# A fused layer's prologue laid out anew: values and logits in one matmul, late Q and K between the first tiles, idle matmuls in front

## The chip, the cores and the metric

One core of a Trainium2 chip runs the whole program. Its engines are TensorE (PE in the profile's rows; its weight loads are PEld), VectorE (DVE), ScalarE (ACT), GpSimd (POOL) and SyncE (SP), which here only starts transfers. The metric is the device time of one execution in microseconds; the kernel before has a median of 1243.9 over three runs. Lower is better.

## What is computed

One transformer layer over 2048 tokens of width 128. The input is normalized, and three things are added up: the input, an attention over the normalized input, and a mixture of experts over it.

```python
xn = layernorm(x)                                  # (2048, 128)
Q, K, V = xn @ Wq.T + bq, xn @ Wk.T + bk, xn @ Wv.T + bv   # 16 heads of 8
scores = einsum('bhqd,bhkd->bhqk', Q, K) / sqrt(8)
attn = softmax(scores, axis=1)                     # over the 16 heads
attention = einsum('bhqk,bhkd->bhqd', attn, V) @ Wo.T + bo

scores_e = sigmoid(xn @ gate_w.T + lb_bias)        # 8 experts
topw, topi = top_k(scores_e, 2); topw = topw / (sum(topw) + 1e-8)
for e in range(8):
    sel = (topi == e).any(-1)
    wmean = sum(topw * (topi == e)) / max(count(topi == e), 1)
    out += where(sel, silu(xn @ gw[e].T) * (xn @ uw[e].T) @ dw[e].T * wmean, 0)
out += silu(xn @ gs.T) * (xn @ us.T) @ ds.T        # shared expert
result = x + attention + out
```

The softmax runs over the heads, not over the keys, and the weight of an expert is a mean over all tokens that chose it.

## The kernel before, in words

The program has a prologue, a loop of 256 steps (one for each 128x128 block of queries and keys: 4 blocks of 512 queries, 16 key tiles, 4 query tiles) and a short end. Each engine has its own program, written out by hand; engines wait for each other through semaphores, and the order of an engine's instructions is the order of its program. Only the prologue is changed. It has these parts, with the lines of the profile.

- **Constants and zeros.** GpSimd writes the identity `ident` (L430), its negative in bf16 `neg_ident` (L432), and two patterns, `sel_pat` and `far_pat` (L439), with affine selects; then small constants, and it zeroes half of `v_pad` (L447). VectorE zeroes the other half (L684).
- **Layer norm.** The tokens come in four chunks of 512, which are sixteen tiles of 128. VectorE takes statistics (L703, L706), adds epsilon (L708), ScalarE takes the square root (L533), VectorE refines the reciprocal (L711 to L715) and normalizes (L717), eight tiles at a time. TensorE transposes the normalized tiles (L897), ScalarE copies them to `xnT` (L539).
- **Projections.** TensorE projects K and Q (L910; an f32 matmul of 512 columns is two instructions in the rows), logits (L926) and values (L917) from `xnT`. VectorE scatters the values into `v_pad` with their bias (L728) and adds the logits' bias (L741).
- **Parts.** K and Q are split into three bf16 parts each: ScalarE adds the bias (L546) and makes part 0 (L549), GpSimd the first remainder (L454), ScalarE part 1 (L556), GpSimd part 2 (L463). SyncE writes the parts to memory chunk by chunk (L342) and stages them, repeated, for the loop (L356, L364), with the values (L369). GpSimd also adds the output bias to x (L469).
- **Routing.** VectorE picks the two best experts of each token (L745 to L766, all small steps that wait for one another), TensorE transposes the choice (L987), ScalarE copies it to `selT` (L560).
- **Tiles of the experts.** Twenty tiles (`TILES`) of 512 tokens by 128 hidden rows: four of the shared expert, then sixteen of the experts, two experts to a tile. For each, TensorE makes the gate (L970), for the sixteen adds minus 2^40 where a token did not choose the expert (L975, from `selT` and `far_pat`), then makes up (L980); ScalarE takes silu (L582), VectorE multiplies (L779). Gates and ups rotate over three banks each of PSUM, which has eight of 512 columns.
- **Mean weights.** Between tiles VectorE computes the routing weights (L793 to L800) and sums them over the tokens (L803, L805), TensorE sums over partitions behind tile 7 (L995), and after two more steps (L809 to L815, L1001) ScalarE folds the mean weights into the down projection (L594).

The down projection itself runs inside the first steps of the loop (L954). The loop's TensorE begins with L1010.

Of the kernel before, what the change touches and what calls it, by code (L numbers as in the profile page):

```python
# [7 lines left out]
ALU = mybir.AluOpType  # L8
# [5 lines left out]
P = 128  # L14
S = 2048
# [26 lines left out]
FAR = float(2 ** 40)  # L42

# [8 lines left out]
def layer_kernel(nc, x_in, w_in, down_in, cols_in, rows_in, out):  # L52
    with ExitStack() as ctx:
# [42 lines left out]
        far_pat = sb("far_pat", [E, E, I], BF16)  # L96
        selT = sb("selT", [E, S], BF16)
# [8 lines left out]
        v_st = sb("v_st", [P, 2, H, 32])  # L106
        k_st = sb("k_st", [ROWS, 2, H, P], BF16)
# [17 lines left out]
        hid_late = ex[:, 6:8, :].rearrange("p c (t n) -> p c t n", n=512)  # L125

# [19 lines left out]
        s_cst = sem("constants_begun")  # L146
        s_vz = sem("v_pad_zeroed")
# [17 lines left out]
        s_lg = sem("logits_ready")  # L165
# [49 lines left out]
        CONSTS = 7 + E  # L215
# [68 lines left out]
        QK_BANK = {(0, 0): 2, (0, 1): 3, (1, 0): 4, (1, 1): 5, (2, 0): 6, (2, 1): 2, (3, 0): 3, (3, 1): 4}  # L284
        V_BANK = (5, 6, 0, 1)
        LOGITS, SELT, SMALL = 7, 7, 6
        GATE_BANK, UP_BANK = (2, 3, 0), (5, 4, 1)
# [4 lines left out]
        TILES = [(c, SHARED) for c in range(4)] + [(c, p) for c in range(4) for p in range(SHARED)]  # L292


        SUMS, MEANS, SPREAD, FOLD = 7, 7, 9, 12
# [31 lines left out]
        def _(sp):  # L327
# [70 lines left out]
            sp.wait_ge(s_vs, 16)  # L398
# [25 lines left out]
        def _(pool):  # L424
# [14 lines left out]
            pool.affine_select(out=far_pat[:, :, :], in_=far_pat[:, :, :], compare_op=ALU.not_equal,  # L439
                               fill=-FAR, base=0, pattern=[[-1, E], [0, I]], channel_multiplier=1  # L440
                               ).then_inc(s_const, 1)
# [15 lines left out]
            def last_parts(c):  # L457

                for n, parts in enumerate((k_parts, q_parts)):
# [5 lines left out]

            remainders(0)
            pool.wait_ge(s_xn, 4)
            pool.wait_ge(s_rows, 16)
            pool.tensor_tensor(x_sb[:, :, :], x_sb[:, :, :],  # L469
                               rows_sb[:, D:2 * D].unsqueeze(1).broadcast_to([P, TT, D]), ALU.add  # L470
                               ).then_inc(s_xbo, 1)
# [5 lines left out]
            for c in range(1, 4):  # L477
                last_parts(c)

# [45 lines left out]
        def _(act):  # L525
# [15 lines left out]
            def first_parts(c):  # L541

                for n, (f, parts, col) in enumerate(((kf, k_parts, 1), (qf, q_parts, 0))):
                    sl = slice(512 * c, 512 * c + 512)
                    act.wait_ge(s_qk, 2 * c + n + 1)
                    act.activation(f[:, sl], bank[QK_BANK[c, n]], ACT.Identity, bias=cols_sb[:, col:col + 1]  # L546
                                   ).then_inc(s_qkf, 1)
                    act.wait_ge(s_qkf, 2 * c + n + 1)
                    act.copy(parts[:, 0, sl], f[:, sl]).then_inc(s_p0, 1)  # L549
# [8 lines left out]
            def selection(c):  # L558

                act.copy(selT[:, 512 * c:512 * c + 512], bank[SELT][32 * c:32 * c + E]).then_inc(s_selc, 1)  # L560

# [6 lines left out]
            first_parts(0)  # L568
            transposed(2)
            transposed(3)  # L570
            second_part(0)
            second_part(1)
            act.wait_ge(s_lb, 1)
            act.activation(rt[:, 1], rt[:, 0], ACT.Exp, scale=-1.0).then_inc(s_le, 1)
            for c in range(1, 4):
                first_parts(c)
            act.preload_act_table_set("silu_and_others")

            for n, (c, p) in enumerate(TILES):
                act.wait_ge(s_gate, n + 1)  # L580
                wait(act, s_g2, n - 1)
                act.activation(silu[:, n % 2, :], bank[GATE_BANK[n % 3]], ACT.Silu).then_inc(s_silu, 1)  # L582
                if n == 0:
# [610 lines left out]
```

## Time and profile before

| | |
|---|---|
| median of three runs | 1243.9 us (1243.08 to 1245.72) |
| the profiled execution, and its span | 1244.65 us, 1242.8 us |
| busy share of the span: TensorE, VectorE, GpSimd, ScalarE | 98%, 95%, 92%, 70% |
| the chain that ended last, by engine | TensorE 92%, VectorE 5%, ScalarE 2%, issue 1% |
| the first matmul of the main loop (L1010) starts | 74.75 us |

The span runs from the first to the last instruction of the profiled execution; the execution's own time has 1.85 us more. Times within the span are in microseconds from its start. A row of the timeline merges neighbouring instructions of the same kind: start, duration until the last of them ends, engine, line, operation, output and inputs, shape, count, and in brackets the idle time before it with what ended it.

### The profile page before, as it was taken

How to read it: one execution, taken by the hardware profiler on the slowest of the kernel's cores; microseconds unless marked ns; L12 is line 12 of the kernel's file. 1: busy time of each engine (PE TensorE's matmuls, PEld its weight loads, DVE VectorE, ACT ScalarE, POOL GpSimd, SP SyncE). 2: the span in 40 equal slices, each digit the busy share in tenths (PEclk: the TensorE clock that was granted, in tenths of full speed). 3: DMA queues.
4: the chain of work that ended last, by engine and by line, in shares of the span. 5: the costliest groups of instructions: out<-in, count | busy, mean ns of one | idle time of the engine just before them, and what ended most of it. 6: DMA issues, size and time to landing. Idle time of an engine off the chain costs nothing.

```text
span 1242.8 us, 38957 instructions
## 1 busy us (share of the span) xinstructions
PE 1213.2 (98%) x15776; PEld 786.7 (63%) x15776; DVE 1180.3 (95%) x648; ACT 864.7 (70%) x1975; POOL 1145.0 (92%) x809
## 2 busy tenths in 40 slices
PE   6999999999999999999998999999999999999997
PEld 4367666666666666666665666666666666666665
DVE  8446999999999999999998999999999999999998
ACT  5435777777777777777776777777777777777773
POOL 5437999999999999999998999999999999999997
PEclk9999999999999999999999999999999999999999
DMA  2510000100010111001010100010011000100100
GB/s 79 125 45 26 29 28 36 36 28 26 36 73 35 33 36 36 27 27 36 36 60 35 42 31 27 36 36 29 25 49 62 32 34 36 36 28 25 36 28 18
DMA packets 32996, 47.76 MB, mean 38 GB/s; under 512 B 14384, under 2 KB 18608, under 8 KB 32944
## 3 DMA queue, kind: packets, MB, share of 16 engines
q1 hardware_dynamic: 32512, 46.60, 10.9%
q8 instruction: 40, 0.66, 0.2%
q10 hardware_dynamic: 432, 0.40, 0.1%
q14 instruction: 12, 0.10, 0.0%
HBM read 26.03 MB, written 4.19 MB: 24 GB/s over the span
## 4 chain that ended last, share of the span: by engine, by line
PE 92%; DVE 5%; ACT 2%; issue 1%; DMA 0%; SPq 0%; DVEq 0%; ACTq 0%
PE context_bank L1068 25%; PE scores L1010 22%; PE normalizers L1080 22%; PE scores L1040 17%; DVE mx L820 2%; PE scores L980 2%; PE context_bank L954 1%; PE scores L970 1%; DVE ex L828 1%; DVE ex L836 1%; PE scores L910 1%; ACT ex L646 0%; PE scores L975 0%; ACT ex L643 0%; DMA x_sb<-x 0%
## 5 line engine op out<-in xcount | busy, mean ns | idle before, releaser
L506 POOL TENSOR_TENSOR xnT<-ex 128x1024 f32<-128x1024 f32 x256 | 618.7, 2417 | 54.4 <-ACT ex L649 54.4
L820 DVE TENSOR_REDUCE mx<-scores 128x128 bf16<-128x2048 f32 x256 | 584.4, 2283 | 20.7 <-PE scores L1010 20.5
L828 DVE TENSOR_TENSOR ex<-ex,normalizers 128x2048 f32<-128x2048 f32 x250 | 569.2, 2277 | 3.0 <-ACT normalizers L612 2.5
L1068 PE MATMUL context_bank<-ex,v_st 128*32 128x128 f32 x8192 | 378.2, 282 | 4.4 <-DVE ex L836 3.9
L511 POOL TENSOR_TENSOR w_sb<-xnT 128x512 f32<-128x512 f32 x256 | 327.5, 1279 | 20.1
L1010 PE MATMUL scores<-q_st,k_st 72*128 72x128 bf16 x4096 | 325.8, 221 | 3.5 <-ACT ex L643 2.5
L1010 PEld LDWEIGHTS scores<-q_st,k_st 72*128 72x128 bf16 x4096 | 231.9, 98 | 114.2 <-issue 91.7
L1080 PE MATMUL normalizers<-w_sb,ident 128*128 128x128 f32 x2048 | 295.2, 287 | 1.4 <-POOL w_sb L511 0.6
L1068 PEld LDWEIGHTS context_bank<-ex,v_st 128*32 128x32 f32 x8192 | 178.4, 108 | 166.0 <-issue 108.8
L1080 PEld LDWEIGHTS normalizers<-w_sb,ident 128*128 128x128 f32 x2048 | 247.8, 191 | 55.8 <-issue 37.3
L1040 PE MATMUL scores<-mx,neg_ident 128*128 128x512 bf16 x1024 | 265.2, 381 | 5.3 <-issue 3.2
L649 ACT ACTIVATE ex<-scores 128x1024 f32<-128x1024 f32 x256 | 264.1, 1032 | 0.2 <-PE scores L1040 0.2
L602 ACT ACTIVATE neg_z<-normalizers 128x128 f32<-128x128 f32 x256 | 71.0, 277 | 204.1 <-PE normalizers L1080 199.9
L643 ACT ACTIVATE ex<-scores 128x512 f32<-128x512 f32 x256 | 152.8, 597 | 42.6 <-PE scores L1040 20.7
L646 ACT ACTIVATE ex<-scores 128x512 f32<-128x512 f32 x256 | 151.7, 592 | 0.0
L1040 PEld LDWEIGHTS scores<-mx,neg_ident 128*128 128x128 bf16 x1024 | 82.0, 97 | 71.6 <-issue 3.9
L607 ACT ACTIVATE newton<-newton,two 128x256 f32<-128x256 f32 x126 | 64.1, 509 | 72.8 <-POOL newton L484 72.7
L491 POOL TENSOR_TENSOR rr<-newton,r 128x256 f32<-128x256 f32 x126 | 91.5, 726 | 0.0
L484 POOL TENSOR_TENSOR newton<-neg_z,r 128x256 f32<-128x256 f32 x126 | 91.5, 726 | 0.0
L619 ACT ACTIVATE r<-ln_z 128x128 f32<-128x128 f32 x252 | 78.1, 310 | 7.9
L617 ACT ACTIVATE ln_z<-neg_z 128x128 f32<-128x128 f32 x252 | 77.2, 306 | 0.1
L612 ACT COPY normalizers<-rr 128x128 f32<-128x128 f32 x250 | 68.2, 273 | 0.0
(119 smaller groups left out, 296.8 us busy)
## 6 DMA issues: line engine op xcount, KB each, us to landing
k_st<-k_parts SPq DMA_DIRECT2D x64, 288.0 KB
v_st<-v_pad SPq DMA_DIRECT2D x64, 256.0 KB, 2.4
q_st<-q_parts SPq DMA_DIRECT2D x48, 96.0 KB
k_parts<-ex SPq DMA_DIRECT2D x12, 128.0 KB, 2.3
q_parts<-ex SPq DMA_DIRECT2D x12, 128.0 KB, 2.4
x_sb<-x SPq DMA_DIRECT2D x4, 256.0 KB, 5.2
out<-hid SPq DMA_DIRECT2D x3, 256.0 KB, 2.6
w_sb<-w SPq DMA_DIRECT2D x1, 640.0 KB, 3.9
```

The source lines that it names most:

```text
L484: pool.tensor_tensor(newton[:, :], pair_of(neg_z, k), pair_of(r0, k), ALU.mult).then_inc(s_nw, 1)
L506: pool.tensor_tensor(sum2[:, j % 2, :], e[:, 0:1024], e[:, 1024:2048], ALU.add).then_inc(s_pair, 1)
L511: pool.tensor_tensor(sum4[:, j % 2, :], sum2[:, j % 2, 0:512], sum2[:, j % 2, 512:1024], ALU.add).then_inc(s_quad, 1)
L643: act.activation(e[:, 1024:1536], bank[bank_of(2, par)], ACT.Exp, scale=SCALE).then_inc(s_e2, 1)
L646: act.activation(e[:, 1536:2048], bank[bank_of(3, par)], ACT.Exp, scale=SCALE).then_inc(s_e3, 1)
L649: act.activation(e[:, 0:1024], own_heads(par), ACT.Exp, scale=SCALE).then_inc(s_e01, 1)
L820: dve.tensor_reduce(mx[:, par, :], all_heads(par), AX.X, ALU.max).then_inc(s_m, 1)
L828: dve.tensor_tensor(e, e, r, ALU.mult).then_inc(s_p, 1)
L1010: ins = pe.matmul(dst[:, P * i:P * i + P], k_st[:, (k // QS) % 2, 4 * g + i, :], q_st[:, k % QS, 4 * g + i, :], start=(i == 0), stop=True, ...
L1040: return pe.matmul(bank[bank_of(g, par)].rearrange("p (h n) -> p h n", n=P), neg_ident[:, :], m, start=False, stop=True, skip_group_check= ...
L1068: ins = pe.matmul(ps_c[32 * jj:32 * jj + 32, P * s:P * s + P], v_st[:, (k // QS) % 2, h, :], ex[:, k % EBUF, P * h:P * h + P], start=False ...
L1080: ins = pe.matmul(z_of(k), ident[:, :], sum4[:, k % 2, P * h:P * h + P], start=(h == 0), stop=(h == 3))
```

## The change

- **Constants.** `far_pat` is 128 partitions wide and holds its pattern in each quadrant of 32 partitions; four affine selects, each waiting for the one before, fill it ahead of the zeroing of `v_pad`. `selT` has the choice of chunk c in rows 32c to 32c+7, and one copy of 128x512 makes it, instead of four of 8x512.
- **Idle matmuls.** TensorE begins with 20 matmuls of 512 columns on `neg_ident`, whose result nobody reads.
- **Values and logits** come from one matmul per tile with 136 columns, in six groups of 3, 3, 2, 3, 3 and 2 tiles, with a bank of PSUM each. VectorE adds the logits' bias for each group; the scatters of all groups stand ahead of the selection.
- **Q and K.** Those of chunks 0 and 1 stay ahead of the tiles, those of chunks 2 and 3 go between the shared tiles 1, 2 and 3, and their biases between the first silu on ScalarE. The transposes of chunks 2 and 3 come behind K and Q of chunk 1.
- **Tiles.** Banks of the first six tiles are listed by hand; silu 0 and 1 write into `v_st`, and the first four silu have no wait for VectorE's products; chunk 3's tiles come before chunk 2's; the selection is transposed behind the gate of tile 3; the routing sums move from tile 7 to 9, the spreading of the means from 9 to 12, the folding from 12 to 14.
- **GpSimd.** The first remainders wait until all tiles are normalized; adding the output bias to x moves behind the last parts.
- **SyncE** waits for the second product (`s_g2` at 2) ahead of every staged tile of values.

```diff
+WARM = 20
-        far_pat = sb("far_pat", [E, E, I], BF16)
-        selT = sb("selT", [E, S], BF16)
+        far_pat = sb("far_pat", [P, E, I], BF16)
+        selT = sb("selT", [P, 512], BF16)
...
+        QK_BANK = {(0, 0): 2, (0, 1): 3, (1, 0): 7, (1, 1): 2, (2, 0): 2, (2, 1): 3, (3, 0): 6, (3, 1): 2}
+        VL_TILES = ((0, 3), (3, 6), (6, 8), (8, 11), (11, 14), (14, 16))
+        VL_BANK = (4, 5, 6, 3, 0, 1)
+        SELT, SMALL = 3, 6
+        GATE_BANK = [4, 6, 0, 4, 3, 0] + [(2, 3, 0)[n % 3] for n in range(6, 20)]
+        UP_BANK = [5, 7, 1, 5, 2, 1] + [(5, 4, 1)[n % 3] for n in range(6, 20)]
...
+        TILES = [(c, SHARED) for c in range(4)] + [(c, p) for c in (0, 1, 3, 2) for p in range(SHARED)]
+        SUMS, MEANS, SPREAD, FOLD = 9, 9, 12, 14
...
             def stage_v(kt, i2):
+                sp.wait_ge(s_g2, 2)
...
+            for c in range(4):
+                wait(pool, s_far, c)
+                pool.affine_select(out=far_pat[:, :, :], in_=far_pat[:, :, :], compare_op=ALU.not_equal,
+                                   fill=-FAR, base=-32 * c, pattern=[[-1, E], [0, I]], channel_multiplier=1
+                                   ).then_inc(s_far, 1)
...
+            pool.wait_ge(s_xn, 4)
             remainders(0)
-            pool.wait_ge(s_xn, 4)
-            pool.wait_ge(s_rows, 16)
-            pool.tensor_tensor(x_sb[:, :, :], x_sb[:, :, :],
...
             for c in range(1, 4):
                 last_parts(c)
+            pool.wait_ge(s_rows, 16)
+            pool.tensor_tensor(x_sb[:, :, :], x_sb[:, :, :],
...
             act.wait_ge(s_wa, 32)
-            first_parts(0)
+            first_part(0)
+            first_part(1)
             transposed(2)
             transposed(3)
-            second_part(0)
-            second_part(1)
-            act.wait_ge(s_lb, 1)
+            first_part(2)
+            act.wait_ge(s_lb, len(VL_TILES))
             act.activation(rt[:, 1], rt[:, 0], ACT.Exp, scale=-1.0).then_inc(s_le, 1)
-            for c in range(1, 4):
-                first_parts(c)
+            first_part(3)
             act.preload_act_table_set("silu_and_others")
             for n, (c, p) in enumerate(TILES):
...
+                if n < 2:
+                    first_part(4 + n)
+                if n == 2:
+                    second_part(0)
+                    second_part(1)
+                    first_part(6)
                     act.wait_ge(s_selT, 1)
-                    for cc in range(4):
-                        selection(cc)
+                    act.copy(selT[:, :], bank[SELT]).then_inc(s_selc, 1)
+                if n == 3:
+                    first_part(7)
+                if 4 <= n < 7:
+                    second_part(2 * n - 6)
+                    second_part(2 * n - 5)
...
+            for g in range(3):
+                logits(g)
+                scatter_values(g)
+            for g in range(3, 6):
+                logits(g)
+            for g in range(3, 6):
+                scatter_values(g)
...
+            pe.wait_ge(s_const, 2)
+            for _ in range(WARM):
+                pe.matmul(ps_z[:, :], neg_ident[:, :], neg_ident[:, :].unsqueeze(1).broadcast_to([P, 4, P]),
+                          start=True, stop=True, skip_group_check=True)
...
             transposes(0)
             transposes(1)
             pe.wait_ge(s_wa, 32)
+            pe.wait_ge(s_xnT, 1)
             project_qk(0)
-            logits(0)
-            logits(1)
-            project_v(0)
-            project_v(1)
+            project_qk(1)
+            pe.wait_ge(s_xnT, 2)
+            for g in range(3):
+                project_vl(g)
+            project_qk(2)
+            pe.wait_ge(s_qkf, 1)
+            project_qk(3)
             transposes(2)
             transposes(3)
...
+            pe.wait_ge(s_xnT, 3)
+            pe.wait_ge(s_qkf, 2)
+            project_vl(3)
+            pe.wait_ge(s_xnT, 4)
+            project_vl(4)
+            project_vl(5)
...
+                if n == 1:
+                    pe.wait_ge(s_qkf, 4)
+                    project_qk(4)
+                    pe.wait_ge(s_vs, 16)
+                    project_qk(5)
+                if n == 2:
+                    pe.wait_ge(s_silu, 2)
+                    project_qk(6)
+                    pe.wait_ge(s_qkf, 5)
+                    project_qk(7)
```

Here `first_part(i)` is bias and part 0 of K (even i) or Q (odd i) of chunk i // 2, `second_part(i)` its part 1, `project_qk(i)` its matmul, and `project_vl(g)` the values and logits of group g. Tile 4, the first with a selection, waits for `s_selc` ahead of its gate, since its bank is the one that held the transposed choice.

## Rows read from the trace of the kernel before

**Rows 1.** Timeline of TensorE: logits, shared and gated tiles, sums, loop.
```profile
20.14 1.95 PE L926 MATMUL context_bank<-w_sb,xnT 128*128 128x8 f32 x16
...
34.68 1.02 PE L970 MATMUL scores<-xnT,w_sb 128*128 128x512 f32 x2
...
36.39 1.02 PE L970 MATMUL scores<-xnT,w_sb 128*128 128x512 f32 x2
37.35 0.39 PE L975 MATMUL scores<-selT,far_pat 8*128 8x512 bf16 x1
...
38.62 1.02 PE L970 MATMUL scores<-xnT,w_sb 128*128 128x512 f32 x2
...
46.52 0.24 PE L995 MATMUL normalizers<-ones_col,route_sums 128*8 128x1 f32 x4 [1.04 <-DVE route_sums L805]
...
74.75 1.64 PE L1010 MATMUL scores<-q_st,k_st 72*128 72x128 bf16 x24
```

**Rows 2.** Chain that ended last, by time: start, duration, what.
```profile
10.59 2.05 PE scores L897 x8
12.64 2.83 PE scores L910 x4
...
45.81 0.37 DVE route_sums L803
```

**Rows 3.** Timeline of GpSimd: selects, zeroing, bias on x, last parts.
```profile
2.25 0.29 POOL L430 TENSOR_SCALAR_AFFINE_SELECT ident<-ident 128x128 f32<-128x128 f32 x1 [0.24 <-POOL far_pat L428]
...
3.37 0.65 POOL L439 TENSOR_SCALAR_AFFINE_SELECT far_pat<-far_pat 8x512 bf16<-8x512 bf16 x1
...
4.44 3.50 POOL L447 MEMSET v_pad<- 128x4096 f32 x1
...
19.43 4.53 POOL L469 TENSOR_TENSOR x_sb<-x_sb,rows_sb 128x2048 f32<-128x2048 f32 x1 [0.16 <-DVE xn L717]
...
37.91 6.79 POOL L463 TENSOR_TENSOR ex<-ex 128x512 bf16<-128x512 f32 x6
```

**Rows 4.** Timeline of VectorE: layer norm, first scatters, first routing step.
```profile
7.62 0.35 DVE L708 TENSOR_SCALAR ln_t<-mv 128x8 f32<-128x8 f32 x1
...
9.33 2.14 DVE L717 TENSOR_SCALAR xn<-x_sb,mv,ln_t 128x128 f32<-128x128 f32 x8
...
13.73 0.17 DVE L708 TENSOR_SCALAR ln_t<-mv 128x8 f32<-128x8 f32 x1
...
15.26 4.09 DVE L717 TENSOR_SCALAR xn<-x_sb,mv,ln_t 128x128 f32<-128x128 f32 x8
19.27 0.87 DVE L728 TENSOR_TENSOR v_pad<-scores,rows_sb 128x128 f32<-128x128 f32 x4
...
22.80 1.24 DVE L745 TENSOR_SCALAR rt<-rt 128x128 f32<-128x128 f32 x1 [0.38 <-ACT rt L574]
```

**Rows 5.** Timeline of TensorE in the loop: L1040 at its first and a later step.
```profile
78.51 1.03 PE L1040 MATMUL scores<-mx,neg_ident 128*128 128x512 bf16 x4
...
656.53 1.03 PE L1040 MATMUL scores<-mx,neg_ident 128*128 128x512 bf16 x2 [3.23 <-issue]
```

**Rows 6.** Timeline of ScalarE: table load, bias of K and of Q.
```profile
14.16 1.28 ACT L566 ACT_TABLE_LOAD   x1
15.46 0.69 ACT L546 ACTIVATE ex<-scores,cols_sb 128x512 f32<-128x512 f32 x1
...
16.70 0.68 ACT L546 ACTIVATE ex<-scores,cols_sb 128x512 f32<-128x512 f32 x1
```

**Rows 7.** Timeline of VectorE: the first step of the routing weights.
```profile
39.09 1.14 DVE L793 SCALAR_TENSOR_TENSOR rs<-rs 128x16 f32<-128x16 f32 x1
```

**Rows 8.** Timeline of SyncE's queue: last parts written, first values staged.
```profile
47.62 1.70 SPq L342 DMA_DIRECT2D q_parts<-ex  x3
...
60.14 3.21 SPq L369 DMA_DIRECT2D v_st<-v_pad  x1
```

**Rows 9.** Stretches: length, busy time of PE, PEld, DVE, ACT, POOL; clock, DMA.
```profile
656.30:659.70 3.40, 3.17 (x20) 1.40 (x20) 0.00 (x0) 2.11 (x3) 0.06 (x1) 0.50 0.12 48
```

More of the change, by code:

```diff
@@ L125, in layer_kernel, with silu_of @@
         hid_late = ex[:, 6:8, :].rearrange("p c (t n) -> p c t n", n=512)
+        def silu_of(n):
+            return silu_first[:, n, :] if n < 2 else silu[:, n % 2, :]
         def hid_of(c, p):
@@ L213, in layer_kernel @@
         s_out = sem("output_written")
-        CONSTS = 7 + E
+        CONSTS = 6 + E
         def wait(eng, s, value):
@@ L539, in transposed, with first_part @@
                 act.copy(xnT[:, 512 * c:512 * c + 512], bank[c % 2]).then_inc(s_xnT, 1)
[L541 to L549, printed above, removed]
+            def first_part(i):
+                c, n = i // 2, i % 2
+                f, parts, col = ((kf, k_parts, 1), (qf, q_parts, 0))[n]
+                sl = slice(512 * c, 512 * c + 512)
+                act.wait_ge(s_qk, i + 1)
+                act.activation(f[:, sl], bank[QK_BANK[c, n]], ACT.Identity, bias=cols_sb[:, col:col + 1]
+                               ).then_inc(s_qkf, 1)
+                act.wait_ge(s_qkf, i + 1)
+                act.copy(parts[:, 0, sl], f[:, sl]).then_inc(s_p0, 1)
             def second_part(i):
@@ L720, in _, with logits, scatter_values @@
                         ins.then_inc(s_xn, 1)
-            def scatter_values(c):
-                dve.wait_ge(s_vp, c + 1)
-                src = bank[V_BANK[c]].rearrange("p (t j i d) -> p t j i d", t=4, j=4, i=4)
+            def logits(g):
+                t0, t1 = VL_TILES[g]
+                dve.wait_ge(s_vp, g + 1)
+                dve.tensor_tensor(rt[:, 0, t0:t1, :], values_and_logits(g)[:, :, D:D + E],
+                                  rows_sb[:, 2 * D:2 * D + E].unsqueeze(1).broadcast_to([P, t1 - t0, E]),
+                                  ALU.add).then_inc(s_lb, 1)
+            def scatter_values(g):
+                t0, t1 = VL_TILES[g]
+                src = values_and_logits(g)[:, :, 0:D].rearrange("p t (j i d) -> p t j i d", j=4, i=4)
                 bias = rows_sb[:, 0:D].rearrange("p (j i d) -> p j i d", j=4, i=4)
                 for i in range(4):
-                    dve.tensor_tensor(v_pad[:, 4 * c:4 * c + 4, :, i, DK * i:DK * i + DK],
+                    dve.tensor_tensor(v_pad[:, t0:t1, :, i, DK * i:DK * i + DK],
                                       src[:, :, :, i, :],
-                                      bias[:, :, i, :].unsqueeze(1).broadcast_to([P, 4, 4, DK]),
+                                      bias[:, :, i, :].unsqueeze(1).broadcast_to([P, t1 - t0, 4, DK]),
                                       ALU.add).then_inc(s_vs, 1)
@@ L734, in _ @@
             dve.wait_ge(s_vz, 2)
-            scatter_values(0)
-            scatter_values(1)
-            dve.wait_ge(s_lg, 1)
+            for g in range(3):
[5 more added lines that the diff above has]
+                scatter_values(g)
             dve.wait_ge(s_const, CONSTS)
-            logits = bank[LOGITS][:, 0:TT * E].rearrange("p (t e) -> p t e", e=E)
-            dve.tensor_tensor(rt[:, 0], logits,
-                              rows_sb[:, 2 * D:2 * D + E].unsqueeze(1).broadcast_to([P, TT, E]),
-                              ALU.add).then_inc(s_lb, 1)
             dve.wait_ge(s_le, 1)
@@ L778, in hidden @@
                 dve.wait_ge(s_um, n + 1)
-                dve.tensor_tensor(hid_of(c, p), silu[:, n % 2, :], bank[UP_BANK[n % 3]], ALU.mult
+                dve.tensor_tensor(hid_of(c, p), silu_of(n), bank[UP_BANK[n]], ALU.mult
                                   ).then_inc(s_g2, 1)
@@ L990, in _ @@
                     ins.then_inc(s_selT, 1)
+                up_bank_free(n)
+                pe.matmul(bank[UP_BANK[n]], w_sb[:, C_U + P * p:C_U + P * p + P], tok,
+                          start=True, stop=True).then_inc(s_um, 1)
+                if n == 1:
[8 more added lines that the diff above has]
+                    project_qk(7)
                 if n == SUMS:
```

127 lines of the change are left out of this document (54 added, 73 removed).

## The prediction

> **What bounds the kernel now.** The span is 1242.8 us, and the profiled execution took 1244.65 with what lies around it (the table). The change touches only what lies ahead of the main loop, whose first L1010 starts at 74.75 [rows 1], so what counts is how much earlier that instruction comes. I read the chain in order of time first [rows 2]; it shows the front in stretches. Up to 10.59 it is the load of x and VectorE's layer norm; TensorE waits. From 10.59 to 45.5 it is TensorE almost without a gap. Then comes a stop for the routing sums (L803), and from 46.7 TensorE again, 2.23 us for each gated tile, from one gate to the next [rows 1]. So a saving must start TensorE earlier, take work from it, or take a stop away; and whatever starts it later is paid in full.
>
> **GpSimd's front.** `far_pat` becomes 128 partitions wide and is filled by four chained affine selects instead of one. The 8x512 select took 0.65, the 128x128 ones 0.29 each [rows 3]. No row has 128x512: from below 0.65 (both shapes fit a cost by elements per partition: 0.25 between starts for 128, 0.62 for 512), from above four times 0.29, 1.17. I take 0.65, since ident's 128 partitions cost nothing extra. Each of the three new ones waits for the one before it; the hand-over lies between nothing (selects without a wait overlap) and the 0.24 of idle before ident [rows 3], and I take 0.2. So the zeroing of half of `v_pad`, 3.50 us from 4.44, starts 3 x 0.85 = 2.5 later, at 6.9, and ends at 10.4 (bounds 9.8 to 12.7).
>
> That is where I see the price of this change. The first L708 on VectorE began at 7.62 and took 0.35, to 7.97, just after that memset's end (4.44 + 3.50 = 7.94); the second one, with GpSimd idle, took 0.17 [rows 4]. The same hold is plain further on: L745 took 1.24, to 24.04, beside GpSimd's L469, which ended at 23.96, and the second eight L717, beside the first remainders, took 4.09 where the first eight took 2.14 [rows 3, 4]. So I let L708 end at 10.45 instead of 7.97: +2.5. ScalarE's square root waits for it, and behind it in VectorE's queue stand five small steps and the eight L717; the first four normalized tiles come at 12.95 instead of 10.45, TensorE's first transpose at 13.05 instead of 10.59.
>
> **TensorE up to the first gated tile.** Before, that tile's gate starts at 36.39, 25.8 after the first transpose. At the rate of the later rows this is 32 logits matmuls x 0.113 = 3.6 (sixteen L926 from 20.14 to 21.95 [rows 1]); 32 value matmuls, which load the same 128x128 weights, another 3.6; 16 transposes at that pace, 1.8; four shared tiles x 1.71 (34.68 to 36.39, four matmuls, 0.43 each [rows 1]) = 6.9; 16 halves of Q and K x 0.43 = 6.9; some 0.4 for the selection, which stays: 23.2. The rest is half speed at the start (the first four L910 took 2.83 on the chain for 1.71 later [rows 2]) and waits for copies.
>
> The change takes the logits matmuls out, -3.6. The value matmuls get 136 columns instead of 128: nothing from below (the weight load sets the pace), 0.43/512 x 8 = 0.007 each from above; I take 0.2 in all. Left: 19.8.
>
> The twenty idle matmuls are 128x512 bf16 like L1040, of which four took 1.03 at full speed and two 1.03 at half [rows 5]: 0.22 and 0.43 each between starts. They begin when neg_ident is done, at 2.9. Before, full speed came some 4 us after the first transpose (L910's 2.83 is 2.2 at half speed and 0.6 at full). If it comes so here, nine run slow and the last ends at 9.3; if it doesn't come, at 11.5. Either is ahead of 13.05. I let the speed last through the gap of 1.6 to 3.8 (rival 1).
>
> The walk: transposes 13.05 to 14.5, the second four waiting 0.5 for their L717; K and Q of chunk 0 to 16.2; eight tiles of values with logits at 0.24 to 18.1; K and Q of chunk 1 to 19.85 (Q's bank waits for ScalarE's first bias, 15.46 to 16.15 before, behind the second square root and a table load of 1.28 [rows 6], now to 18.65: just in time); transposes to 20.75; 0.4 for ScalarE, whose bias and part copy (1.24 for the two, 15.46 to 16.70 [rows 6]) stand twice ahead of the xnT copy; eight tiles of values to 23.05. Then four shared tiles, four K and Q, and the selection, 6.9 + 3.4 + 0.5 = 10.8: tile 4's gate could start at 33.85.
>
> **What must be ready by then.** VectorE: the last L717 are no longer held, since the remainders now wait for all of them (1.95 back; behind the remainders stand only the last parts, which wait for the selection anyway), so xn ends at 19.9. Six logits adds and 24 scatters, 0.2 each or less, follow as the values land; they read PSUM, and beside GpSimd's L469 four of them took 0.87 [rows 4]. The last add is at 23.35, the last scatter at 25.2. The selection chain starts there, 2.4 later than before, but takes 5.2 instead of 6.1, since x + bo no longer holds L745: it ends at 30.4, and TensorE asks at 32.5. ScalarE: exp, a part copy and the table load to 26.3, one silu, then from chunk 2's K at 27.5 three times bias and part copy (1.24), two silu, two second parts and the one selection copy, each of 128x512 like the bias and its 0.69 at most [rows 6], taken at 0.5 to 0.6 where the next overlaps: 33.95. Tile 4's gate waits for that copy, and everything on TensorE behind it: it starts at 34.0, **2.4 earlier** than 36.39. Selections from other row quadrants I price like L975, 0.39 alone [rows 1]: no row has them, and 0.1 more or less on each of twelve would be 1.2 either way.
>
> **The stop for the sums.** TensorE stood idle for 1.04 before L995 [rows 1], since VectorE's steps from L793 on were held, the first for 1.14, by GpSimd's last parts, which ran until 44.70 [rows 3, 7]. After, the same steps follow tiles 5 and 6, and the sums stand behind tile 9, which ends at 34.0 + 6 x 2.23 = 47.4. GpSimd's last parts now end at 47.2 (second part at 31.65, then fourteen tensor_tensor at 1.12 each, 6.79 for six [rows 3]), so each of six two-input steps may be held for as long as one of those: the first four from 39.25 to 42.6, the next three to 46.4, the sums at 47.75. A stop of 0.4 stays: **0.65 saved**.
>
> **Hidden.** K and Q parts leave 2.5 later: the last issue ends at 51.8 instead of 49.3, the first staged values at 65.9 instead of 63.4 [rows 8]; the loop begins at 71.7, so 5.8 are in hand. Chunk 2's tiles, now last, wait for the parts written (54); TensorE is there at 62. x + bo (4.53) runs at 47 to 52 and is wanted after the loop's start; without that cover it would cost its 4.53. The new wait ahead of each staged value tile has long been met; behind it stand only SP's next transfers.
>
> Sum: 2.4 + 0.65 = 3.05 off the span, 1239.75, or 1241.6 with the 1.85 around it; the median of 1243.9 is 0.75 under that execution, so **1240.9**.
>
> **Rivals.** 1. *The speed is lost again.* In the main loop TensorE stood idle for 3.23 ahead of 656.53, and the stretch from 656.3 to 659.7 was granted 0.50, the lower level of 1.2 GHz [rows 5, 9]. The gap of 1.6 to 3.8 straddles that. Then the stretch from the first transpose to the end of chunk 0's Q takes 4.9 as before (10.59 to 15.47 [rows 2]) instead of 3.15; with the second transposes' wait in both, some 1.5 is returned: **1242.4**. For it: that row. Against it: the gap may be the shorter one. The Trainium skill (TensorE: Matmul & The Clock Gate, HAM oscillation) says that a TensorE idle long enough between two bursts of matmuls is throttled again, so that the next burst starts cold; by that rule with the longer gap the warm-up buys nothing, and the trace at 656 agrees.
>
> 2. *L708 isn't held.* Its 0.35 could be a first-use cost. Then TensorE starts at 10.59 at full speed, tile 4's gate comes at 31.6, and the stop for the sums goes wholly: 4.8 + 1.0 = 5.8, **1238.1**. Against it: the end 0.03 behind the memset's. The Trainium skill (SBUF — State Buffer, Who interferes with whom) has a VectorE instruction in a two-port mode, which tensor_scalar can enter, wait out a whole GpSimd instruction that was issued first; by that rule it is held, and the 4.09 of the second L717 agrees.
>
> 3. *Slower.* The idle 3.23 at 653 was pure issue (no engine to wait for), with 3.4 us at half speed behind it [rows 5, 9], some 1.7 lost. The program ahead of the loop changes its length, so such a stop could come at a second jump. It decides if it comes at all, as 4.9 is more than 3.05: **1245.8**. Against it: the loops themselves are unchanged.
>
> **How the numbers follow.** Forecast 0.42, rival 1 0.28, rival 2 0.14, rival 3 0.06, the rest 0.10 (the selects at 1.17 each, which would hold L708 2.1 longer and leave 1.0; stops that I did not see). A measurement of this kernel can tell about 0.2%, 2.5 us, from no change; its three runs spread over 2.6. The forecast lies 0.5 beyond that line and counts as faster by two thirds, rival 1 mostly as the same, rival 2 as faster: faster 0.50, same 0.40, slower 0.10. The range goes from just under rival 2 to over rival 1: 1237.5 to 1243.7.
>
> **What would show it.** Right: the zeroing of `v_pad` on GpSimd ends near 10.4 and the first L708 with it; first transpose near 13.05; the first K matmul at 0.59; tile 4's gate near 34.0; a stop of under 0.7 at the sums; first L1010 of the loop near 71.7. Wrong: L708 at 0.35 or less beside the memset (rival 2), K matmuls near 1.2 (rival 1), ScalarE releasing tile 4's gate more than a microsecond late, or a loop longer than its 1168.

## The result and the profile after

The median went from 1244.61 us (16 runs, 1243.08 to 1246.81) to **1241.61** (16 runs, 1238.06 to 1244.10): ratio 0.9976 [0.9968, 0.9984], 3.0 us less. The profiled execution shows less of it: 1244.02, span 1242.2, which is 0.6 under the one before. It lies at the upper end of its sixteen runs, so its rows tell which steps happened in it, and the medians tell what the change is worth.

| from the profiled execution | before | after | change |
|---|---|---|---|
| first transpose on TensorE | 10.59 | 12.90 | +2.3 |
| gate of tile 4 | 36.39 | 35.50 | -0.9 |
| idle time ahead of the sums | 1.04 | none | -1.0 |
| first L1010 of the loop (now L1064) | 74.75 | 72.85 | -1.9 |
| from there to the end of the span | 1168.1 | 1169.4 | +1.3 |

Timeline of GpSimd after (start, duration, instructions), against [rows 3]: four selects, the zeroing of `v_pad`, the last parts, and the bias on x, now last.
```profile
3.37 3.06 POOL L459 TENSOR_SCALAR_AFFINE_SELECT far_pat<-far_pat 128x512 bf16<-128x512 bf16 x4
...
6.84 3.51 POOL L467 MEMSET v_pad<- 128x4096 f32 x1
...
42.29 6.87 POOL L483 TENSOR_TENSOR ex<-ex 128x512 bf16<-128x512 f32 x6
49.12 4.53 POOL L497 TENSOR_TENSOR x_sb<-x_sb,rows_sb 128x2048 f32<-128x2048 f32 x1
```

Timeline of VectorE after, against [rows 4, 7]. L729 is the old L706, L731 is the old L708, L740 the old L717, L776 the old L745, L822 to L829 the steps from L793 to L800.
```profile
6.91 0.64 DVE L729 BATCH_NORM_AGGREGATE mv<-stats 128x2 f32<-128x6 f32 x8
7.58 2.79 DVE L731 TENSOR_SCALAR ln_t<-mv 128x8 f32<-128x8 f32 x1
...
16.14 0.17 DVE L731 TENSOR_SCALAR ln_t<-mv 128x8 f32<-128x8 f32 x1
...
17.67 2.14 DVE L740 TENSOR_SCALAR xn<-x_sb,mv,ln_t 128x128 f32<-128x128 f32 x8
...
26.78 0.21 DVE L776 TENSOR_SCALAR rt<-rt 128x128 f32<-128x128 f32 x1
...
40.94 0.31 DVE L822 SCALAR_TENSOR_TENSOR rs<-rs 128x16 f32<-128x16 f32 x1
...
41.57 0.79 DVE L824 TENSOR_TENSOR rs<-rs 128x16 f32<-128x16 f32 x1
42.40 1.07 DVE L825 TENSOR_TENSOR rs<-rs 128x16 f32<-128x16 f32 x1
...
44.11 0.59 DVE L827 TENSOR_TENSOR rt<-rt,rs 128x128 f32<-128x128 f32 x1
44.74 1.13 DVE L828 TENSOR_TENSOR rt<-rt,rs 128x128 f32<-128x128 f32 x1
45.90 1.13 DVE L829 TENSOR_TENSOR rt<-rt 128x128 f32<-128x128 f32 x1
```
The zeroing runs from 6.84 to 10.35 and the held L731 ends at 10.37, 2.4 later than L708 did. Not every VectorE instruction is held: L729, just ahead, ran almost wholly beside the same zeroing and took 0.64, as it did before (6.94 to 7.58). The second L731 takes 0.17, and the second eight normalized tiles take 2.14 instead of 4.09. The selection's L776 takes 0.21 instead of 1.24.

Timeline of TensorE after, against [rows 1, 5]: idle matmuls, transposes, K and Q of chunk 0, values with logits, tile 4's gate, the selection of tile 8 (the first in a row quadrant other than the first), the sums, the loop, and the stop in the loop.
```profile
2.85 6.79 PE L923 MATMUL normalizers<-neg_ident 128*128 128x512 bf16 x20 [2.85 <-POOL neg_ident L449]
12.90 0.66 PE L931 MATMUL scores<-ident,xn 128*128 128x128 f32 x4 [3.26 <-DVE xn L740]
13.93 0.74 PE L931 MATMUL scores<-ident,xn 128*128 128x128 f32 x4 [0.37 <-DVE xn L740]
14.47 3.54 PE L938 MATMUL scores<-xnT,w_sb 128*128 128x512 f32 x4
17.84 1.55 PE L944 MATMUL scores<-w_sb,xnT 128*128 128x136 f32 x12
...
22.68 2.12 PE L944 MATMUL scores<-w_sb,xnT 128*128 128x136 f32 x16 [0.24 <-ACT xnT L560]
...
35.50 1.13 PE L1012 MATMUL scores<-xnT,w_sb 128*128 128x512 f32 x2
...
45.48 0.39 PE L1017 MATMUL scores<-selT,far_pat 8*128 8x512 bf16 x1
...
49.09 0.24 PE L1049 MATMUL normalizers<-ones_col,route_sums 128*8 128x1 f32 x4
...
72.85 1.64 PE L1064 MATMUL scores<-q_st,k_st 72*128 72x128 bf16 x24
...
654.02 1.89 PE L1094 MATMUL scores<-mx,neg_ident 128*128 128x512 bf16 x4 [3.24 <-issue]
```
Stretches of after (length, busy time of PE, PEld, DVE, ACT, POOL, then the granted clock and DMA): idle matmuls, gap, transposes, K and Q, and what follows the stop in the loop.
```profile
2.80:9.70 6.90, 6.79 (x20) 2.45 (x20) 6.74 (x18) 0.82 (x1) 6.47 (x17) 1.00 0.87 248
9.70:12.90 3.20, 0.00 (x0) 0.00 (x0) 2.75 (x11) 0.21 (x1) 0.65 (x1) 1.00 0.46 182
12.90:14.40 1.50, 1.13 (x8) 0.89 (x9) 1.50 (x8) 0.59 (x1) 0.00 (x0) 0.99 0.00 0
14.40:17.70 3.30, 3.30 (x6) 1.41 (x5) 2.78 (x21) 1.92 (x3) 0.00 (x0) 0.50 0.01 2
...
654.00:662.90 8.90, 8.88 (x63) 5.28 (x64) 4.11 (x2) 3.50 (x8) 4.37 (x3) 0.50 0.03 12
```
Timeline of TensorE before, K and Q of chunk 0 for comparison:
```profile
12.44 3.02 PE L910 MATMUL scores<-xnT,w_sb 128*128 128x512 f32 x4
```
The idle matmuls end at 9.64, a gap of 3.26 follows, and the transposes still run at full speed. Then the granted clock falls to 0.50 (the lower level, 1.2 GHz) just where K and Q of chunk 0 begin, and those four take 3.54, more than the 3.02 of before. Gates stay 2.23 apart, and the selections of all four row quadrants take 0.38 or 0.39. Ahead of the sums nothing is idle any more. In the loop the stop for issue is as long as before (3.24 against 3.23 [rows 5]), but the half speed behind it lasts until 662.9, 8.9 from the stop's end, where before it ended at 659.7, 3.2 from the stop's end [rows 9]. From the end of the stop to the end of the span after takes 588.2 and before 586.3, 1.9 more; from the loop's start to there after was 0.6 shorter, for which the rows show no reason. Together that is the loop's extra 1.3.

### The profile page after: what moved, and what is told of

Its sections match the earlier page's. It is cut to its first block, busy times and chain, and to the rows that moved or that the text cites. A ratio compares the mean times of both kernels' runs of the same rounds, so it can differ in the third digit from the quotient of the medians.

```text
span 1242.2 us, 39009 instructions
## 1 busy us (share of the span) xinstructions
PE 1217.7 (98%) x15764; PEld 787.0 (63%) x15764; DVE 1179.7 (95%) x661; ACT 863.2 (69%) x1972; POOL 1145.6 (92%) x812
## 4 chain that ended last, share of the span: by engine, by line
PE 92%; DVE 5%; ACT 2%; issue 1%; DMA 0%; SPq 0%; DVEq 0%; ACTq 0%
PE context_bank L1122 25%; PE scores L1064 22%; PE normalizers L1134 22%; PE scores L1094 17%; DVE mx L849 2%; PE scores L1033 2%; PE context_bank L976 1%; DVE ex L857 1%; PE scores L1012 1%; DVE ex L865 1%; PE scores L938 1%; ACT ex L669 0%; PE scores L1017 0%; ACT ex L666 0%; DMA x_sb<-x 0%
## 5 line engine op out<-in xcount | busy, mean ns | idle before, releaser
L849 DVE TENSOR_REDUCE mx<-scores 128x128 bf16<-128x2048 f32 x256 | 584.2, 2282 | 21.7 <-PE scores L1064 21.6
L1064 PE MATMUL scores<-q_st,k_st 72*128 72x128 bf16 x4096 | 325.8, 221 | 3.5 <-ACT ex L666 2.5
L1064 PEld LDWEIGHTS scores<-q_st,k_st 72*128 72x128 bf16 x4096 | 232.2, 98 | 113.9 <-issue 93.0
L1094 PE MATMUL scores<-mx,neg_ident 128*128 128x512 bf16 x1024 | 266.1, 382 | 5.3 <-issue 3.2
L666 ACT ACTIVATE ex<-scores 128x512 f32<-128x512 f32 x256 | 152.8, 597 | 44.2 <-PE scores L1094 21.6
L1094 PEld LDWEIGHTS scores<-mx,neg_ident 128*128 128x128 bf16 x1024 | 81.1, 98 | 73.1 <-issue 4.5
```

The costliest lines, as they stand in the source:

```text
L666: act.activation(e[:, 1024:1536], bank[bank_of(2, par)], ACT.Exp, scale=SCALE).then_inc(s_e2, 1)
L849: dve.tensor_reduce(mx[:, par, :], all_heads(par), AX.X, ALU.max).then_inc(s_m, 1)
L1064: ins = pe.matmul(dst[:, P * i:P * i + P], k_st[:, (k // QS) % 2, 4 * g + i, :], q_st[:, k % QS, 4 * g + i, :], start=(i == 0), stop=True, ...
L1094: return pe.matmul(bank[bank_of(g, par)].rearrange("p (h n) -> p h n", n=P), neg_ident[:, :], m, start=False, stop=True, skip_group_check= ...
```

## The experiments

Each was timed in five rounds beside the kernel before. The first four shared one set of runs of it (median 1245.72), the last four another (1246.24); the row of after is the result above, with a set of its own (1244.61). So the ratios can be set side by side, and the times less well. "Loop" is the start of its first L1010 in the profiled execution. The theory was that the hold of L708 costs 2.5 and the logits in the values give 3.6, with the clock's fall in the gap as the open point; the rivals are stated with each run.

| run | ratio [95%] | us | gate of tile 4 | loop |
|---|---|---|---|---|
| before | 1 | 1244.6 to 1246.2 | 36.39 | 74.75 |
| after | 0.9976 [0.9968, 0.9984] | 1241.61 | 35.50 | 72.85 |
| zeroing ahead of the selects | 0.9944 [0.9929, 0.9959] | 1238.43 | 31.28 | 68.63 |
| the same, no idle matmuls | 0.9961 [0.9946, 0.9976] | 1241.14 | 33.43 | 70.78 |
| after, no idle matmuls | 0.9987 [0.9978, 0.9996] | 1244.45 | 34.84 | 72.18 |
| after, 32 idle matmuls | 0.9970 [0.9959, 0.9982] | 1242.35 | 33.79 | 71.14 |
| after, logits apart | 0.9999 [0.9990, 1.0008] | 1245.79 | 38.37 | 75.71 |
| before, L708 held | 1.0014 [1.0005, 1.0023] | 1247.84 | 39.08 | 77.12 |
| before, idle matmuls | 0.9999 [0.9990, 1.0008] | 1245.22 | 37.81 | 75.05 |
| the same, remainders wait | 0.9995 [0.9986, 1.0004] | 1245.80 | 36.53 | 73.78 |

**Zeroing ahead of the selects.** After, with GpSimd's four selects moved behind the first remainders.
```diff
-            for c in range(4):
-                wait(pool, s_far, c)
-                pool.affine_select(out=far_pat[:, :, :], ...
             pool.wait_ge(s_xn, 4)
             remainders(0)
+            pool.wait_ge(s_cst, 4)
+            for c in range(4):
+                wait(pool, s_far, c)
+                pool.affine_select(out=far_pat[:, :, :], ...
```


> The changed kernel with its four far_pat selects moved from ahead of the zeroing of v_pad to behind GpSimd's first remainders, where GpSimd has nothing to do until the selection is made. My theory: the zeroing ends by 7.4, the first L708-step (7.58) is not held and takes 0.2 instead of 2.79, the first transpose comes at 10.4 instead of 12.90, the gap behind the idle matmuls (they end at 9.65) shrinks from 3.26 to 0.8 and the full speed lasts, so K and Q of chunk 0 take 1.72 instead of 3.33. The first gated tile's gate comes at 31.6 instead of 35.50, and the loop's first matmul at 68.3 to 69.5 instead of 72.85. Against the kernel before the time falls by 5 to 6.5 us (the changed kernel: 3.0). Rival: the hold was paid in a wait that something else would have made anyway (ScalarE's chain to the selection copy, or VectorE's scatters ahead of the selection); then the gate does not come before 34 and the gain over the changed kernel is under 1 us.

It measured 0.9944, 7.0 less than before [5.1, 8.8], somewhat more than the 5 to 6.5 expected; beside after's 0.9976 that is 0.0032, or 4.0 us. Timeline of VectorE in it (L732 is the old L708):
```profile
7.68 0.17 DVE L732 TENSOR_SCALAR ln_t<-mv 128x8 f32<-128x8 f32 x1
```
Timeline of TensorE in it:
```profile
2.85 7.08 PE L924 MATMUL normalizers<-neg_ident 128*128 128x512 bf16 x20 [2.85 <-POOL neg_ident L449]
10.39 0.66 PE L932 MATMUL scores<-ident,xn 128*128 128x128 f32 x4 [0.45 <-DVE xn L741]
...
11.90 1.88 PE L939 MATMUL scores<-xnT,w_sb 128*128 128x512 f32 x4
...
31.28 1.12 PE L1013 MATMUL scores<-xnT,w_sb 128*128 128x512 f32 x2
...
68.63 1.64 PE L1065 MATMUL scores<-q_st,k_st 72*128 72x128 bf16 x24
```
The zeroing ends at 7.33 here, that instruction takes 0.17, and TensorE starts 2.51 earlier. So it was the zeroing that held it, and a first-use cost is out. The gap behind the idle matmuls shrinks to 0.45, K and Q run in 1.88, and the gate comes 4.2 earlier than in after: 2.5 of the hold and 1.7 of the clock. This version beats both kernels.

**L708 held in the kernel before.** Its one select is done four times in a chain; what the kernel computes does not change.
```diff
-            pool.affine_select(out=far_pat[:, :, :], ...
-                               ).then_inc(s_const, 1)
+            for c in range(4):
+                wait(pool, s_far, c)
+                pool.affine_select(out=far_pat[:, :, :], ...
+                                   ).then_inc(s_far, 1)
```


> The kernel before with only this added: its far_pat select (8x512) is done four times in a chain, with the same result, so that the zeroing of v_pad starts later. My theory: the zeroing ends near 10.4, the first L708 is held until then (2.8 instead of 0.35), the first transpose comes at 12.9 to 13.1 instead of 10.59, and everything behind it on TensorE is later by nearly as much: the loop begins at 76.8 to 77.3 instead of 74.75, and the kernel is 2.0 to 2.5 us slower. Rival: the front has slack behind it (TensorE's 46 us of work are not reached by it, or the second half's layer norm gains what the first lost); then the time rises by less than 0.7 us.

It measured 1.0014, +1.75 us [0.6, 2.9], and the loop began 2.37 later. Timeline of VectorE in it (L711 is the old L708):
```profile
7.74 2.61 DVE L711 TENSOR_SCALAR ln_t<-mv 128x8 f32<-128x8 f32 x1
```
The hold alone, in the other kernel, has the price forecast: 2.4 at the loop, of which 1.75 is measured at the end, with 2.4 inside its interval. The rival's slack (under 0.7) would only just fit the interval, but not the loop's start.

**No idle matmuls.**
```diff
-WARM = 20
+WARM = 0
```


> The changed kernel without the twenty idle matmuls. My theory: in the changed kernel the full speed that they bring is lost again in the gap of 3.26 before the first transpose in many executions, so without them the profile looks as the changed kernel's from there on: transposes at half speed, K and Q of chunk 0 in about 2.9, loop from 72.5 to 73.2; the median is 0.3 to 1.2 us above the changed kernel's, that is 2.0 to 2.7 us under the kernel before. Rival: the idle matmuls work in every execution that is not profiled; then the median rises by 1.5 us over the changed kernel's, to 1.5 us under the kernel before. Second rival: they bring nothing at all, and the median stays 3.0 us under.

It measured 0.9987, or 1.6 less than before [0.5, 2.7]; beside after that is 0.0011 more, about 1.4 us. This is the first rival's 1.5 rather than the theory's 0.3 to 1.2, but the two intervals overlap, so it is not clear of the noise. Timeline of TensorE in it:
```profile
12.99 2.05 PE L931 MATMUL scores<-ident,xn 128*128 128x128 f32 x8 [12.99 <-DVE xn L740]
14.84 2.50 PE L938 MATMUL scores<-xnT,w_sb 128*128 128x512 f32 x4
```
Here the profiled executions say the opposite of the medians: without idle matmuls K and Q took 2.50, since full speed came during them, and the loop began 0.67 earlier than in after's. When full speed comes differs from one execution to the next: without idle matmuls the same four took 3.02 in the kernel before, 3.34 in the run with L708 held, and 3.62 in the one with the zeroing first below. Beside the execution shown here, after's idle matmuls bought nothing: they moved the slow stretch from the transposes onto K and Q. The median's 1.4 suggests that it isn't so in every execution; how often was not seen, as only one execution has a trace.

**32 idle matmuls**, which end later and leave a shorter gap.
```diff
-WARM = 20
+WARM = 32
```


> The changed kernel with 32 idle matmuls instead of 20: twelve more at 0.22 each, so the last begins near 11.9 instead of 9.27, and 0.7 of gap stays before the first transpose at 12.90. My theory: the full speed lasts, K and Q of chunk 0 take 1.72 instead of 3.33, the first gated tile's gate comes at 34.0 as forecast, the sums stop TensorE for 0.3 to 1.0, and the loop begins at 71.3 to 72.0; the median is 0.5 to 1.3 us under the changed kernel's (3.5 to 4.3 us under the kernel before), and the executions spread less. Rival: the speed falls for another reason than the gap (the sparse transposes themselves); then K and Q still take 3.3 and the time is the changed kernel's.

It measured 0.9970, 3.7 less than before, and its six runs lie within 2.2 us (1240.94 to 1243.16) where after's sixteen span 6.0; six span less than sixteen anyway, so this shows little. From after it can't be told by the medians (0.0006). Timeline of TensorE in it:
```profile
2.85 8.69 PE L923 MATMUL normalizers<-neg_ident 128*128 128x512 bf16 x32 [2.85 <-POOL neg_ident L449]
12.89 0.66 PE L931 MATMUL scores<-ident,xn 128*128 128x128 f32 x4 [1.36 <-DVE xn L740]
...
14.41 1.88 PE L938 MATMUL scores<-xnT,w_sb 128*128 128x512 f32 x4
...
33.79 1.12 PE L1012 MATMUL scores<-xnT,w_sb 128*128 128x512 f32 x2
...
47.37 0.25 PE L1049 MATMUL normalizers<-ones_col,route_sums 128*8 128x1 f32 x4
```
A stretch of the same execution, at the place where after's clock fell:
```profile
14.40:17.70 3.30, 3.30 (x20) 2.34 (x19) 2.78 (x21) 1.94 (x3) 0.00 (x0) 1.00 0.01 2
```
With 1.36 of gap instead of 3.26 the speed lasts, K and Q take 1.88, and everything behind stands 1.71 earlier than in after: gate at 33.79, loop at 71.14. Up to the loop this execution is the one the forecast describes, but for the stop for the sums, which is gone where 0.4 was forecast. The rival, that the sparse transposes themselves lose the speed, did not come: the same transposes ran here, and the speed stayed.

**Zeroing first and no idle matmuls.** Both edits together.

> The kernel of the first experiment (the far_pat selects moved behind the first remainders) without the twenty idle matmuls: what the idle matmuls are worth when the gap behind them is short. My theory: the first transposes and most of K and Q of chunk 0 run at half speed, the loop begins at 69.6 to 70.2 instead of 68.63, and the kernel is 1.0 to 1.6 us slower than that one, 5.4 to 6.0 us faster than before. Rival: the waits behind take it in, and the difference is under 0.4 us.

It measured 0.9961, 0.0017 (2.1 us) above the version with idle matmuls, more than the 1.0 to 1.6 expected, with overlapping intervals; the loop began 2.15 later. Timeline of TensorE in it:
```profile
10.47 2.05 PE L932 MATMUL scores<-ident,xn 128*128 128x128 f32 x8 [10.47 <-DVE xn L741]
12.32 3.62 PE L939 MATMUL scores<-xnT,w_sb 128*128 128x512 f32 x4
```
With a gap of 0.45 the idle matmuls do what they are for: transposes and K and Q in 3.39 (10.39 to 13.78) instead of 5.47 (10.47 to 15.94). That is 2.1 in one execution of each.

**Logits apart again**, as a second matmul of 8 columns on each tile, in the new order.
```diff
-                    ins = pe.matmul(values_and_logits(g)[:, t - VL_TILES[g][0], :], xnT[:, P * t:P * t + P],
-                                    w_sb[:, C_V:C_V + D + E], start=True, stop=True)
+                    for lo, hi in ((0, D), (D, D + E)):
+                        ins = pe.matmul(values_and_logits(g)[:, t - VL_TILES[g][0], lo:hi],
+                                        xnT[:, P * t:P * t + P],
+                                        w_sb[:, C_V + lo:C_V + hi], start=True, stop=True)
```


> The changed kernel with the merging alone undone: for each tile the values (128 columns) and the logits (8 columns) come from two matmuls into the same bank, sixteen more pairs of instructions, 32 in all at 0.113 = 3.6, less 0.2 for the columns. My theory: TensorE's work is the path all the way from the first transpose to the loop, so 3.0 to 3.4 of this come back: the loop's first matmul at 75.8 to 76.3 where the speed falls as in the changed kernel's profile (72.85), and the time 3.0 to 3.4 above the changed kernel's, that is equal to the kernel before within 0.8 us. Rival: waits for ScalarE and VectorE ahead of the selection copy take in part of it; then it is under 2 us above the changed kernel.

It measured 0.9999: the whole gain is gone. Against after that is 0.0023, 2.9 us; the loop began 2.86 later, a little under the 3.0 to 3.4 expected. Timeline of TensorE in it:
```profile
12.90 2.14 PE L931 MATMUL scores<-ident,xn 128*128 128x128 f32 x8 [4.04 <-DVE xn L740]
14.83 2.60 PE L938 MATMUL scores<-xnT,w_sb 128*128 128x512 f32 x4
17.27 2.74 PE L945 MATMUL scores<-w_sb,xnT 128*128 128x128 f32 x24
...
23.84 3.74 PE L945 MATMUL scores<-w_sb,xnT 128*128 128x128 f32 x32 [0.24 <-ACT xnT L560]
```
The 2.86 at the loop is not the price of the logits alone. The idle matmuls ended at 8.86 here, the gap was 4.04, and the granted clock was 0.50 from 12.8 to 16.2 instead of from 14.4 to 17.8, so that transposes and K and Q took 4.37 (12.90 to 17.27) where after's took 4.94. From start to next start, eight tiles of values and logits take 3.49 (17.27 to 20.76) and 3.59 (23.84 to 27.43) where after's take 1.85 (17.84 to 19.69) and 1.96 (22.68 to 24.64): the second matmul costs 3.3. The merged matmul is the part that pays.

**Idle matmuls in the kernel before.**
```diff
+            pe.wait_ge(s_const, 2)
+            for _ in range(WARM):
+                pe.matmul(ps_z[:, :], neg_ident[:, :], neg_ident[:, :].unsqueeze(1).broadcast_to([P, 4, P]),
+                          start=True, stop=True, skip_group_check=True)
```


> The kernel before with the twenty idle matmuls alone. They end near 9.6, the first transpose is at 10.59, so the full speed should last: K and Q of chunk 0 in 1.72 instead of 2.83. My theory: it brings under 0.4 us, because the transposes of chunk 3 then wait for the last L717, which GpSimd's first remainders hold until 19.35 in the kernel before too (there that transpose started at 19.40); the loop begins at 74.4 to 74.8. Rival: the speed is worth its 1.5 wherever it comes; the loop begins at 73.0 to 73.4 and the kernel is 1.3 to 1.7 us faster than before.

It measured 0.9999, no gain, and the loop began 0.3 later. Timeline of TensorE in it:
```profile
12.03 1.88 PE L915 MATMUL scores<-xnT,w_sb 128*128 128x512 f32 x4
...
19.42 0.66 PE L902 MATMUL scores<-ident,xn 128*128 128x128 f32 x4 [1.50 <-DVE xn L718]
19.91 1.90 PE L931 MATMUL context_bank<-w_sb,xnT 128*128 128x8 f32 x16
```
A stretch of the same execution behind those logits:
```profile
22.30:25.00 2.70, 2.70 (x5) 1.14 (x4) 2.45 (x2) 1.60 (x4) 1.68 (x1) 0.50 0.00 0
```
The early K and Q do run at full speed, but what that wins is waited away at 19.42, where the transposes of chunk 3 stand for the held L718, and then the clock falls: tile 4's gate comes 1.4 late, and the stop for the sums, gone here too, gives 1.04 of it back. The expectation had the first half of this and not the second.

**The same, with the remainders behind the normalizing**, as the change has them.
```diff
-            remainders(0)
             pool.wait_ge(s_xn, 4)
+            remainders(0)
```


> The kernel before with the twenty idle matmuls and GpSimd's first remainders made to wait until all tiles are normalized; adding the output bias to x stays behind them. My theory: the last L717 are no longer held (2.14 instead of 4.09 for eight), chunk 3 is transposed at 17.6 to 17.9 instead of 19.40, and now the idle matmuls pay: the loop begins at 73.0 to 73.6 instead of 74.75, 1.0 to 1.7 us faster than before. Rival: the bias on x, which now runs from 19.8 to 24.4, holds the first step of the selection as before, and the selection becomes what TensorE waits for; then under 0.5 us comes of it.

It measured 0.9995, -0.6 us [-1.7, +0.5]: less than was expected, and not to be told from nothing. That is the rival's number, but not its mechanism: TensorE does not wait for the selection. The wait for L718 is gone (2.14 for eight), but tile 4's gate stands at 36.53 (36.39 before [rows 1]), and the loop's 0.97 come from the stop for the sums. The bias on x, still early here, holds the selection's first step from 21.24 for 3.11, and the granted clock fell again although TensorE had work all along; stretches of this execution:
```profile
19.00:21.60 2.60, 2.60 (x17) 2.05 (x17) 0.65 (x2) 1.53 (x5) 2.60 (x2) 1.00 0.02 6
...
22.30:25.00 2.70, 2.70 (x4) 1.00 (x3) 2.67 (x2) 2.27 (x4) 1.97 (x1) 0.50 0.00 0
```
So the rest of the new order could not be priced in the old kernel: the clock took what it gave.

## Why the prediction came out as it did

The forecast was 1240.9, 3.05 less than before; the medians differ by 3.0. That the two agree this closely is in part luck: the measured gain has an interval of 2.0 to 4.0, and the forecast counted on a speed that the profiled execution lost, while it gave the stop for the sums too little. One step of it failed in the profiled execution, one term was mis-sized, the loop's length, taken as given, was not kept, and the others stood.

- **The hold of L708: right in place and cause.** Forecast: zeroing to 10.4, L708 to 10.45, first transpose 13.05. Trace: 10.35, 10.37, 12.90. The selects were taken at 0.85 from one to the next; four took 3.06, that is 0.80. The run with the zeroing first takes the hold away, the held kernel before puts it in. The Trainium skill (SBUF — State Buffer, Who interferes with whom) has tensor_scalar, in its two-port modes, wait out a GpSimd instruction that was issued first; the 2.79 beside a memset against 0.17 without one agrees.
- **Logits in the values: right.** The forecast was 3.6 less 0.2. The rows of the run with logits apart give 3.3 for the two groups of eight tiles; the 2.9 at the loop is that less what its execution won by the clock, and the 2.9 of the ratios has an uncertainty that covers both. Sixteen matmuls for eight tiles took 1.85 and 1.96, where I had 1.92.
- **"I let the speed last through the gap": failed in the profiled execution.** The idle matmuls ended at 9.64, so the gap was 3.26, near the long end of the 1.6 to 3.8; the speed did not last, and rival 1 is what the trace shows; the sign named for it was K matmuls near 1.2, and the longest took 1.06 (later ones 0.59). K and Q took 3.37 (14.47 to 17.84) where 1.7 was forecast, and that is the whole of the gate's 35.50 against 34.0: the run with 32 idle matmuls, in which the speed lasts, has it at 33.79. Against its own execution rival 1 gives 1243.15 (1242.4 + 0.75); with the 1.3 that the loop took more and the 0.4 below that is 1244.05, and 1244.02 was measured. At the median the idle matmuls are still worth some 1.4 where the forecast had 1.5, so in other executions the speed may last; that is inferred from medians whose intervals overlap, and not shown. The Trainium skill (TensorE: Matmul & The Clock Gate, HAM oscillation) has a burst of matmuls start cold when TensorE idled long enough ahead of it. The trace agrees that the speed is lost but not that the burst starts cold: its first 1.5 us ran at 0.99, and the slow stretch hit the K and Q behind it.
- **The stop for the sums: mis-sized.** 0.4 was to stay; nothing stayed, neither in after nor in the run with 32 idle matmuls, which keeps the speed (VectorE ready at 46.62, the sums at 47.37 with nothing idle ahead of them). I charged six two-input steps with a whole GpSimd tensor_tensor of 1.12 each, 6.7. They took 0.31, 0.79, 1.07, 0.59, 1.13 and 1.13, together 5.02: the first two and the fourth waited for a part of one only.
- **The loop's start.** 71.7 was forecast, 72.85 measured; with the speed kept 71.14. The 1.15 is 1.7 of the clock less the 0.4 that did not stay and 0.15 of an earlier first transpose.
- **Rival 2's world, built.** L708 not held, gate at 31.6, 5.8 off the time: in the run with the zeroing first the gate is at 31.28, the loop begins 6.1 earlier, and the time is 7.0 less [5.1, 8.8]. The rival was false of this change, but its price was about right. That its 1238.1 lies so near the 1238.43 is in part chance, as that run stood beside a kernel before of 1245.72 and not of 1243.9.
- **Rival 3: not seen.** One stop for issue of some 3 us, as before. But a loop longer than its 1168, which I took as given, was a sign of being wrong, and in the profiled execution it came, by another way than rival 3's second stop: 1169.4, with 1.9 more behind that same stop, where the half speed lasted longer, and 0.6 less ahead of it.
- **Hidden work stayed hidden.** The last issue of a Q part ended at 53.84 (forecast 51.8), that of the first staged values at 67.68 (forecast 65.9), 5.2 ahead of the loop, and nothing was idle ahead of its first matmul; the bias on x ran from 49.12 to 53.65.

Open: how often the speed is lost in the gap, and so what the idle matmuls are worth in after at the median; why the granted clock fell in the kernels before with idle matmuls while TensorE had work; and what the late K and Q and the late bias on x are worth alone in the new kernel, which was not tried.

## What to carry to other kernels

A constant that is built ahead of a long memset on GpSimd moves that memset's end, and a VectorE instruction that overlaps it can wait for that end, however small it is (L708 did, the aggregate ahead of it did not): put the long memset first, and what is needed late (here the selects, 4.0 us with the clock) behind the first user. Idle matmuls must reach up to the first real one: in the six profiled executions that have them the speed lasted with 0.34 to 1.36 between them (in the two of the kernel before it fell later, at 22), and was lost with 3.26 and 4.04, with 3.26 just where the long matmuls stood. And where a matmul of few columns loads the same weights as a larger one, as the logits did with the values, a merged one saves the small one's time almost whole (3.3 for sixteen tiles).

## What was not expected of the hardware

- The granted clock can fall while TensorE is working: in after as the transposes ended (14.4), and in the kernel before with idle matmuls and late remainders with TensorE busy for all of 19.0 to 21.6.
- The same stop for issue in the loop cost different amounts. The kernel before with idle matmuls stood for 2.83 at 652 and kept full speed there; its loop took 1164.4, and that execution (1241.3) was 3.4 under the next of its kernel. Of the 3.6 that this loop is shorter than before's, 1.9 lie behind the stop, 0.4 in it, and 1.3 ahead of it, unexplained. After stood for 3.24 and ran at half speed to 662.9, for 1169.4. This spread, 5 us, is larger than most parts of this change, and none of them is known to cause it.
- The mean granted clock of every execution is on record, and the time goes with it. Of after's sixteen the seven at 0.994 or 0.995 took 1241.47 to 1244.10, the eight at 0.997 or 0.999 took 1238.06 to 1241.74. The profiled one had 0.995; where the others lost the speed is not seen.

Timeline of TensorE in the kernel before with idle matmuls, behind that stop: four L1045 in 1.03, the time of full speed, where after's L1094 took 1.89.
```profile
655.10 1.03 PE L1045 MATMUL scores<-mx,neg_ident 128*128 128x512 bf16 x4 [2.83 <-issue]
```
